# Attention heads in twos share a PSUM bank, the second head's matmul taking out the first's scores

### What is the reference?

```python
q = (xq @ Wq + bq).reshape(b, lq, h, dk).transpose(0, 2, 1, 3)
k = (xkv @ Wk + bk).reshape(b, -1, h, dk).transpose(0, 2, 1, 3)
v = (xkv @ Wv + bv).reshape(b, -1, h, dk).transpose(0, 2, 1, 3)
scores = jnp.einsum('bhqd,bhkd->bhqk', q, k) / jnp.sqrt(jnp.float32(dk))
scores = jnp.where(mask, scores, jnp.float32(-1000000000.0))
prob = jax.nn.softmax(scores, axis=-1)
out = jnp.einsum('bhqk,bhkd->bhqd', prob, v)
out = out.transpose(0, 2, 1, 3).reshape(b, lq, d)
return out @ Wo + bo
...
x = _L0_xattn_ref(x, ctx_1024, mask_bk0, mask_bf1, ...)   # self, cross, feed-forward
x = _L1_xattn_ref(x, ctx_1024, ctx_1024, mask_ik1, ...)   # cross, layer norm
```

### Which lines change?

A slot's head is taken in a new order: slots 0 and 1 are the first heads of pairs 0 and 1, slots 2 and 3 the second heads of the same pairs, and so on. A second head uses the bank of its first. The rows 0 to 47 of its keys' stack hold the first head's keys times -1, so that one matmul, adding onto the bank, takes out the first head's scores and adds its own. The bias, and for the second pass the maximum too, is handled by the same means. GpSimd makes the negated keys of the first eight heads; they go through an image of their own. Weights for values and outputs are permuted on the host to the new order of heads.

```diff
-IMG_WRITES = 16 * 2 * PARTS
-STACK_READS = 16 * 4
-STACK_PARTS = ((0, 2), (2, 5), (5, 8))
+IMG_WRITES = 16 * 3 * PARTS
+STACK_READS = 16 * 5
+STACK_PARTS = ((0, 2), (2, 6), (6, 8))
...
+def pair_of(slot):
+    return 2 * (slot // 4) + slot % 2
+
+def second(slot):
+    return slot // 2 % 2
+
 def head_of(slot):
-    return slot // 2 + (slot % 2) * PAIRS
+    return pair_of(slot) + second(slot) * PAIRS
...
# write_stacks (SyncE)
+                reached(sp, k_minus_set, a, 1, 1)
+                apart(sp, sp_passed)
+                for c, part in enumerate((0, 1, 0)):
+                    sp.dma_start(k_minus_img[a.p, c].rearrange("r j q -> j r q"), k_minus[:, part].bitcast(F32)
+                                 ).then_inc(img_written[a.p], 16)
# read_stacks (SyncE)
+                sp.dma_start(k_stack[a.p][0:HALF_ROWS, PAIRS + first:PAIRS + end, :].bitcast(F32),
+                             k_minus_img[a.p][:, :, j, :].rearrange("c r j q -> (c r) j q")).then_inc(sem_, 16)
# scores (TensorE)
-                              q_stack[b.p][0:STACK_ROWS, slot // 2, q * P:(q + 1) * P],
-                              k_stack[b.p][0:STACK_ROWS, head_of(slot), :], start=True, stop=True)
+                              q_stack[b.p][0:STACK_ROWS, pair_of(slot), q * P:(q + 1) * P],
+                              k_stack[b.p][0:STACK_ROWS, head_of(slot), :],
+                              start=(q == 0 and not second(slot)), stop=True, skip_group_check=True)
# scores_less_max (TensorE)
-                mm(ps_t[slot % 2][:], ident16[:], bias_c[c.p][:], start=True, stop=False, skip_group_check=True)
+                if not second(slot):
+                    mm(ps_t[slot % 2][:], ident16[:], bias_c[c.p][:], start=True, stop=False, skip_group_check=True)
# row_max (VectorE)
+                if second(slot):
+                    nc.vector.tensor_reduce(mx[b.p][:, :, h], ps_s[slot % 2][:].rearrange("p (t q) -> p t q", t=HALVES),
+                                            AXIS.X, ALU.max).then_inc(max_set, 2)
+                    return
# normalise (VectorE)
-                of = ps_d[q][:].rearrange("p (j t c) -> p j t c", t=2, c=32)
-                to = ctx_tok[:, q].rearrange("p (t j r) -> p j t r", t=2, r=HEAD)
-                by = rcp[:, q].rearrange("p (j t) -> p j t", t=2)
-                nc.vector.tensor_tensor(to, of[:, :, :, 0:HEAD], by[:, :, :, None].broadcast_to([P, PAIRS, 2, HEAD]),
+                of = ps_d[q][:].rearrange("p (s c) -> p s c", c=32)[:, :, 0:HEAD]
+                to = ctx_tok[:, q].rearrange("p (s r) -> p s r", r=HEAD)
+                nc.vector.tensor_tensor(to, of, rcp[:, q, :, None].broadcast_to([P, HEADS, HEAD]),
                                         ALU.mult).then_inc(normed, 1)
# hand_over (ScalarE)
-                for t_ in range(2):
-                    src = v_a[c.p][:, :, t_ * P:(t_ + 1) * P].rearrange("p m (j r) -> p m j r", r=HEAD)
-                    dst = v_c[c.p][:].rearrange("p m (j t) c -> p t m j c", t=2)[:, t_, :, :, 0:HEAD]
-                    out = nc.scalar.copy(dst, src)
...
+                nc.scalar.copy(v_c[c.p][:, :, :, 0:HEAD], v_a[c.p][:].rearrange("p m (s r) -> p m s r", r=HEAD)
+                               ).then_inc(handed, 1)
# lo_k (GpSimd)
+                reached(pool, k_lo, a, 1, 1)
+                apart(pool, pool_passed)
+                nc.gpsimd.tensor_scalar(k_minus[:], k_parts[:, :, 0, :].bitcast(F32), -1.0, None, ALU.mult
+                                        ).then_inc(k_minus_set, 1)
```

More of the change, by code:

```diff
@@ L67 @@
 ACT = mybir.ActivationFunctionType
+AXIS = mybir.AxisListType
 class Unit:
@@ L178, in build @@
         max_sign = sb("max_sign", [P, HEADS])
+        k_minus = sb("k_minus", [P, 2, TOKENS], F32R)
         xq = two("xq", [P, HALVES, TOKENS])
@@ L234, in build @@
         k_img = nc.dram_tensor("k_img", [2, PARTS, HEAD, PAIRS, HALVES, TOKENS], F32).ap()
+        k_minus_img = nc.dram_tensor("k_minus_img", [2, PARTS, HEAD, PAIRS, TOKENS], F32).ap()
         m_img = nc.dram_tensor("m_img", [2, 2, 2, PAIRS, TOKENS], F32).ap()
@@ L253, in build @@
         max_set, m_lo, rcp_set, normed = sem("max_set"), sem("m_lo"), sem("rcp_set"), sem("normed")
-        y_set, d_half_done, handed_v = sem("y_set"), sem("d_half_done"), sem("handed_v")
+        y_set, d_half_done = sem("y_set"), sem("d_half_done")
         d_done, ln_stats, ln_aggr, ln_gamma, ln_out = (
@@ L258, in build @@
         sums_out, ctx_out, handed, relu_done = sem("sums_out"), sem("ctx_out"), sem("handed"), sem("relu_done")
-        q_lo, k_lo, rstd_set = sem("q_lo"), sem("k_lo"), sem("rstd_set")
+        q_lo, k_lo, rstd_set, k_minus_set = sem("q_lo"), sem("k_lo"), sem("rstd_set"), sem("k_minus_set")
         dve_passed, pool_passed, sp_passed = sem("dve_passed"), sem("pool_passed"), sem("sp_passed")
@@ L499, in scores_less_max @@
                               k_stack[c.p][0:MAX_ROWS, head_of(slot), k * P:(k + 1) * P],
-                              q_stack[c.p][0:MAX_ROWS, slot // 2, :], start=False, stop=(k == HALVES - 1),
+                              q_stack[c.p][0:MAX_ROWS, pair_of(slot), :], start=False, stop=(k == HALVES - 1),
                               skip_group_check=True)
@@ L1074, in words @@
         return np.ascontiguousarray(mask).view(np.int32)
+    by_slot = np.concatenate([np.arange(HEAD) + HEAD * head_of(s) for s in range(HEADS)])
     ins = {
@@ L1083 @@
         "b1": columns(a["L0_xattn_b1"]), "b2": columns(a["L0_xattn_b2"]),
-        "bv0": a["L0_xattn_sbv"][None], "bv1": a["L0_xattn_cbv"][None],
+        "bv0": a["L0_xattn_sbv"][None, by_slot], "bv1": a["L0_xattn_cbv"][None, by_slot],
         "gamma": a["L1_xattn_gamma"][None], "beta": a["L1_xattn_beta"][None],
@@ L1090 @@
     sign[0:2, 0:PAIRS] = -1.0
+    sign[0:2, PAIRS:HEADS] = 1.0
     sign[2:4, PAIRS:HEADS] = -1.0
@@ L1093 @@
     for c in "qkvo":
-        ins[f"w{c}0"] = a[f"L0_xattn_sW{c}"]
-        ins[f"w{c}1"] = a[f"L0_xattn_cW{c}"]
-        ins[f"w{c}2"] = a[f"L1_xattn_W_{c.upper()}"].T
+        for s, w in enumerate((a[f"L0_xattn_sW{c}"], a[f"L0_xattn_cW{c}"], a[f"L1_xattn_W_{c.upper()}"].T)):
+            ins[f"w{c}{s}"] = w[:, by_slot] if c == "v" else w[by_slot] if c == "o" else w
     nc = bacc.Bacc("TRN2", target_bir_lowering=False, num_devices=1)
```

### Where does the old version spend its time?

How to read it: one execution, slowest core, us unless ns; L and a number is a source line. 1 busy time by engine, 2 the same in 40 slices (tenths; PEclk the granted TensorE clock), 3 DMA queues, 4 the chain that set the end, 5 groups by cost and what they waited for, 6 DMA issues and landing times.

```text
span 829.1 us, 18349 instructions
## 1 busy us (share of the span) xinstructions
PE 738.0 (89%) x5568; PEld 602.2 (73%) x5568; DVE 508.0 (61%) x2089; ACT 387.6 (47%) x764; POOL 150.9 (18%) x208
## 2 busy tenths in 40 slices
PE   2468949989799899999999999999999999999973
PEld 2356837877687677788888888888888877877752
DVE  5276827877667777737373645455464688777532
ACT  1424625565445555535353535444443555544630
POOL 3111501141211111202021111111010223230111
PEclk9969969999989999999999999999999999999995
DMA  3645654545665546625162535343352556554001
GB/s 101 168 139 156 171 164 145 164 131 174 198 190 167 182 132 181 162 83 158 68 177 65 174 88 161 84 150 109 122 141 90 167 159 185 174 150 130 30 26 38
DMA packets 103314, 113.10 MB, mean 136 GB/s; under 512 B 17296, under 2 KB 83856, under 8 KB 103152
## 3 DMA queue, kind: packets, MB, share of 16 engines
q1 hardware_dynamic: 99936, 106.73, 44.1%
q10 hardware_dynamic: 2464, 3.08, 1.2%
q0 software_dynamic: 848, 2.50, 0.8%
HBM read 67.45 MB, written 44.83 MB: 135 GB/s over the span
## 4 chain that ended last, share of the span: by engine, by line
PE 67%; DMA 15%; SPq 5%; DVE 4%; issue 4%; ACT 3%; POOL 2%; ACTq 0%; DVEq 0%; POOLq 0%
PE ps_a L436 12%; DMA k_img<-k_parts 10%; PE ps_s L470 9%; PE ps_t L498 7%; PE ps_t L496 7%; PE ps_o L513 7%; PE ps_d L581 7%; PE ps_d L570 7%; DMA q_stack<-q_img 4%; PE ps_d L545 3%; SPq L327 3%; SPq L346 2%; PE ps_d L552 2%; PE ps_d L532 1%; PE ps_d L524 1%
## 5 line engine op out<-in xcount | busy, mean ns | idle before, releaser
L713 DVE CUSTOM_DVE_ANT_0 ps_s<-ps_s,bias 128x256 f32<-128x256 f32 x768 | 305.8, 449 | 130.6 <-PE ps_s L470 130.3
L896 ACT ACTIVATE probs<-ps_t 128x512 f32<-128x512 f32 x384 | 226.0, 598 | 253.7 <-PE ps_t L498 248.8
L498 PE MATMUL ps_t<-q_stack,k_stack 100*128 100x256 f32 x768 | 229.7, 383 | 0.0
L470 PE MATMUL ps_s<-k_stack,q_stack 96*128 96x256 f32 x768 | 181.2, 321 | 51.4 <-DMA q_stack<-q_img 46.3
L470 PEld LDWEIGHTS ps_s<-k_stack,q_stack 96*128 96x128 f32 x768 | 125.8, 200 | 81.7 <-DMA q_stack<-q_img 29.7
L498 PEld LDWEIGHTS ps_t<-q_stack,k_stack 100*128 100x128 f32 x768 | 154.1, 201 | 10.4
L496 PE MATMUL ps_t<-bias_c,ident 128*128 128x512 bf16 x384 | 152.6, 397 | 1.1 <-ACT probs L896 1.0
L713 DVE DVE_READ_ACCUMULATOR2_ANT mx<- 128x1 f32 x768 | 107.4, 140 | 0.0
L513 PE MATMUL ps_o<-probs,v_c 128*32 128x256 f32 x1536 | 102.8, 385 | 0.0
L988 POOL TENSOR_TENSOR xq_parts<-xq,xq_parts 128x512 fp32r<-128x512 f32 x24 | 30.5, 1271 | 293.7 <-ACT xq_parts L856 248.1
L993 POOL TENSOR_TENSOR q_parts<-qf,q_parts 128x512 fp32r<-128x512 f32 x24 | 30.5, 1271 | 218.2 <-ACT q_parts L861 218.2
(11 more groups left out here) (96 smaller groups left out, 832.7 us busy)
## 6 DMA issues: line engine op xcount, KB each, us to landing
q_img<-q_parts SPq DMA_DIRECT2D x72, 256.0 KB
k_img<-k_parts SPq DMA_DIRECT2D x72, 256.0 KB
k_stack<-k_img SPq DMA_DIRECT2D x96, 144.0 KB, 3.1
q_stack<-q_img SPq DMA_DIRECT2D x96, 144.0 KB, 3.3
k_stack<-k_img SPq DMA_DIRECT2D x48, 96.0 KB, 2.3
q_stack<-q_img SPq DMA_DIRECT2D x48, 96.0 KB, 2.3
x_wait<-res SPq DMA_DIRECT2D x16, 256.0 KB, 2.1
xq<-x_wait SPq DMA_DIRECT2D x16, 256.0 KB, 3.4
```

The source lines that it names most:

```text
L470: last = mm(ps_s[slot % 2][:, q * TOKENS:(q + 1) * TOKENS], q_stack[b.p][0:STACK_ROWS, slot // 2, q * P:(q + 1) * P], k_stack[b.p][0:STACK ...
L498: last = mm(ps_t[slot % 2][:, k * TOKENS:(k + 1) * TOKENS], k_stack[c.p][0:MAX_ROWS, head_of(slot), k * P:(k + 1) * P], q_stack[c.p][0:MAX ...
L713: nc.vector.tensor_tensor_reduce(at, at, bias[b.p][:, q], 1.0, -HUGE, ALU.add, ALU.max, mx[b.p][:, q, h:h + 1]).then_inc(max_set, 1)
L896: nc.scalar.activation(probs[:, slot // 4 % 2, slot % 4], ps_t[slot % 2][:], ACT.Exp, scale=SCALE).then_inc(exp_done, 1)
```

### How fast was the old version?

| | before |
|---|---|
| time, median of 3 runs | 832.59 us (826.08 to 833.5) |
| span of the profiled execution | 829.1 us |
| PE busy | 738.0 us (89%) |
| PE weight loads busy | 602.2 us (73%) |
| DVE busy | 508.0 us (61%) |
| ACT busy | 387.6 us (47%) |
| POOL busy | 150.9 us (18%) |
| share of the chain that ended last: PE, DMA, SyncE's queue, DVE | 67%, 15%, 5%, 4% |
| mean granted TensorE clock | 0.959 |
| moved by DMA | 113.10 MB |

### What was predicted before the run?

TensorE was taken to bound the middle stage, the stacks' loop through device memory the 16 outer units. 832.6 less 15 (middle stage) and 2 (tail), plus 42 (3 us net in 14 outer units), gave about 857 us, range 826 to 882.

### What happened to the run time?

The edit cost 13.0% of the run time.

| | before | after |
|---|---|---|
| time, median of 4 runs | 833.05 us (826.08 to 834.14) | 939.94 us (937.85 to 940.52) |
| ratio to before | 1 | 1.130, 95% interval 1.125 to 1.135 |
| profiled execution: span | 829.1 us | 938.5 us (its own time 940.52 us) |
| PE busy | 738.0 us (89%) | 735.0 us (78%) |
| DVE busy | 508.0 us (61%) | 485.3 us (52%) |

What follows compares the result with a forecast made beforehand.

Steps and rivals of the forecast that it cites:

- savings: Fewer bias matmuls and reduces: 15 us in the middle stage, 2 us at the tail, 0.9 us in each of 14 outer units.
- negated keys' writes and fifth reads: Outer stages, 14 units: 2.5 to 3.5 us a unit for three added image writes, 0.4 us for the extra read's issue.
- middle group of four pairs: At slot 4 in 14 outer-stage units: four pairs instead of three to read, 0.6 us a unit.
- key projection, image writes, reads: Chain setting a unit's period in the first and last stages: TensorE slots 0 to 6, key projection, ScalarE, writes, reads.
- middle stage: About 300 to 663 us, TensorE busy nearly without a gap: fewer bias matmuls save 1.9 us a unit, 15 over eight.
- the tail: End of the kernel: the only gain counted for shorter VectorE work, 2 us in all.
- The single reduce: VectorE: one reduce over 512 columns at 0.6 us replaces two fused ones, about 4.6 us of VectorE a unit.

### Why the prediction failed: right direction, less than a quarter of the size

The forecast was 857 us with a range of 826 to 882, slower for the reason that added traffic lengthens the loop that feeds the stacks. The measured time is 940 us, 107 us more than before where 24 were forecast.

**The main cause.** The change made the loop through SyncE's queue and device memory longer in two ways, and that loop sets the pace in 16 of 24 units. (1) The middle group of stacks grew from three pairs to four, so that its reads may be issued only after slot 1 of the running step has been scored, and everything SyncE issues after it comes late. With that one line alone in the old kernel the time rose from 829.9 to 878.3 us, 48.4 us; with only the longer wait and the old groups by 27.9 us. (2) The negated keys' three writes and the fifth reads alone made 895.9 us, 66.0 us. Both together in the old kernel made 132.5 us, 18 us more than their sum, and beside them the savings took 25.6 us off again. The last two numbers are what is left over between runs, so that the sum closes by itself: 48.4 + 66.0 + 18.1 - 25.6 = 106.9.

| term | forecast, us | measured, us |
|---|---|---|
| negated keys' writes and fifth reads | 2.9 to 3.9 in each of 14 units, about 48 | 66.0 |
| middle group of four pairs | 0.6 in each of 14 units, about 8 | 48.4, of it 27.9 for the wait |
| both together, beyond their sum | nothing | 18 |
| savings | 15 + 2 + 0.9 in each of 14 units, about 30 | 25.6 beside the other parts |

**Where it was lost.** The traces cut at the first query image write of a step (the last column of the table is the time from the last cut to the end of the span), in us. "New groups" is the old kernel with the borders (0,2), (2,6), (6,8) alone, "traffic" the old kernel with the negated keys' writes and reads alone, "both" has the two; "savings" is the changed kernel without either, with the borders (0,2), (2,4), (4,8):

| kernel | to the cut of step 13 | eight middle steps | last three steps | rest |
|---|---|---|---|---|
| before | 348.9 | 308.8 | 80.3 | 91.1 |
| new groups | 377.8 | 319.9 | 86.3 | 94.0 |
| traffic | 396.9 | 309.3 | 93.4 | 94.2 |
| both | 433.1 | 327.6 | 101.0 | 98.5 |
| after | 421.4 | 321.8 | 99.0 | 96.2 |
| savings | 344.3 | 313.6 | 83.6 | 88.7 |

**The step that failed: the middle group was priced by its bytes alone.** The forecast gave the fourth pair 0.6 us at slot 4, the slot that needs the middle group. It read the diff's new group borders as a size, and did not follow them into the condition `2 * end`. That condition says when a group's part of the buffer may be overwritten: the last pass of the unit two before, which used the same buffer, must have scored so many slots, 12 now in place of 10, and slots 10 and 11 of that unit are scored in slots 0 and 1 of the running step. SyncE's waits show it: 19.6 us in 14 waits for the last pass before, 72.7 us in 23 waits after.

**With it the path was wrong.** The forecast saw the loop run through the key projection and ScalarE to the image writes. Before the change it did: SyncE waited for ScalarE's keys in 23 of 24 units. In the kernel after it did in 4, with only the longer wait in 7, with only the traffic in 14: SyncE itself had become the late link. The bias matmuls saved still helped, but by another way than the forecast's: the last pass came to its slot 11 sooner, and the middle group went out 2.1 to 2.2 us after slot 0 in the outer units of the kernel after, 3.0 to 3.1 us in most of them with both parts and no savings. Over the ten outer steps from the third to the twelfth, SyncE issued the first query write 15.7 us after slot 0 in the mean where it had been 11.9 us before the change, although the queries themselves held it up in only 2 of 24 units. The share of SyncE's queue in the chain that ended last went from 5% to 27%. The Trainium skill (DMA: Bandwidth & Descriptors, Anatomy of one DMA) states the rule behind it, in a section on transfers that GpSimd issues but of DMA engines as such: the DMA engines do not wait on semaphores, any such wait is made on the issuing sequencer before dispatch. The traces agree: the added 53 us of waiting stand on SyncE's queue, and the transfers behind it in program order move with it.

**What was right: the direction, and nearly the price of the traffic.** The forecast had the outer stages bound by "key projection, image writes, reads" and gave the added writes and reads 2.9 to 3.9 us a unit. With the traffic alone the twelve steps ahead of the middle ones grew by 4.0 us each, the last three by 4.4 us, the rest of the span by 3 us, and the middle stage stayed (308.8 and 309.3). So this term was somewhat too small both in its price and in its number of units.

**The middle stage went the other way.** It was to give back 15 us, 1.9 us a unit for eight bias matmuls of 0.23 us. It lost 13 us (308.8 to 321.8). The new groups alone lose 11 there (319.9): TensorE comes to slot 4 before the late middle group in each of these 8 steps (6.1 us), and its granted clock fell a little, from 1.00 to 0.995. Beside both parts the savings give 5.8 us (327.6 to 321.8). Even without the parts the stage didn't get shorter: TensorE was busy 8.7 us less there (297.8 against 306.5), at a granted clock of 0.984 in place of 1.00, and idle 13.4 us more, of it 7.8 us at slot 8 and 4.3 us for VectorE's maxima.

**The savings came out near their forecast, but not where it had them.** About 30 us were forecast and 25.6 measured beside the other parts (21.7 by the spans of the two profiled executions). The middle stage gave 5.8 of these 21.7 us where 15 were forecast. The rest of the span gave 15.9 us where the forecast had 12.6 and 2 for the tail, and that this came out about right is in part luck, for it came by the way just told and not by an earlier key projection. Without those parts they gave only 4.2 us (828.3 against 832.5, with groups (0,2), (2,4), (4,8)): as the two banks are shared here, both heads of two pairs are taken within four slots, so the borders of the groups must fall on even pairs, and the last group is then due by slot 8. TensorE waited for transfers 34 times there, 63.8 us in all, against 46.3 before, and 19 of the waits (18.9 us) were at slot 8. No run had the savings without any change of groups, so what they are worth by themselves stays open.

**VectorE.** The single reduce was estimated at 0.6 us and took 685 ns, against 2 x (454 + 142) = 1,192 ns for the two fused ones, so half a microsecond less for every second head. The Trainium skill (VectorE: DVE Perf Modes, The perf-mode tier table) lists `tensor_reduce` as having only the 1x mode; the run's 1.34 ns an element is of one shape alone and can't show which mode it was. The forecast counted 2 us of gain for the shorter VectorE work. The sign was wrong, for what counted was the waits: the dear heads now come two in a row, and TensorE waited 12.8 us for the maxima of the fused reduces in the kernel after, 16.0 us with the savings alone, 4.4 before.

### What carries over to other kernels?

When a change moves the borders of what is loaded in pieces, follow each border into every condition computed from it, the one that frees the buffer as well as the one that waits for the data: here the forecast's term for the size was 8 us in all, and two more slots to wait for alone cost 28 us. In a loop in which one queue issues all transfers in a fixed order, a wait added early in the order delays all that is issued after it, so price it by what stands behind it and not only by the engine that consumes the data. Before arithmetic is replaced by data sent through device memory, look whether that path has slack; here it had none in 16 of 24 units, and savings of 25.6 us stood against 132.5 us.

### What did the runs show that had not been expected?

**The waits lower the clock, and the same matmuls take longer.** The granted TensorE clock at the start of steps (start:end us and length, busy times, PEclk, DMA share, GB/s) in the kernel after, behind waits of 5.77, 3.61 and 5.51 us:

```profile
761.20:766.00 4.80, 4.74 (x21) 4.32 (x22) 3.05 (x12) 2.52 (x5) 0.00 (x0) 0.50 0.32 75
795.40:800.00 4.60, 4.57 (x20) 4.21 (x21) 3.06 (x12) 2.52 (x5) 0.00 (x0) 0.50 0.29 73
829.20:834.00 4.80, 4.74 (x21) 4.32 (x22) 3.06 (x12) 2.52 (x5) 0.00 (x0) 0.50 0.32 76
```

and in the kernel before, behind waits of 1.30 and 2.33 us:

```profile
700.30:705.00 4.70, 4.67 (x44) 4.02 (x48) 4.28 (x21) 2.81 (x6) 0.89 (x1) 1.00 0.80 207
284.30:289.00 4.70, 4.63 (x28) 4.00 (x28) 3.24 (x15) 2.50 (x5) 0.00 (x0) 0.69 0.87 231
```

After the longer waits the engine did about 21 matmuls in these stretches in place of 44, at the 1.2 GHz level. All 16 waits at slot 0 were over 3.5 us in the kernel after, and the granted clock of the 4.7 us behind them was 0.50 to 0.60 but for the first; in the kernel before 4 of the 16 were that long. Slots 0 and 1, for which the middle group waits, lie in just that stretch. The Trainium skill (TensorE: Matmul & The Clock Gate, HAM oscillation) describes this pattern, in which waits for transfers between bursts of matmuls make each burst start at the lower clock; the trace agrees, at 0.50.

How much of the time goes this way can be read roughly from TensorE's busy time, for the old kernel and its variants run the same 5,568 matmuls: 738.0 us before (mean granted clock 0.959), 755.1 us with the new groups (0.936), 752.8 us with the traffic (0.927), 774.9 us with both (0.916). The kernel after and the one with the savings alone also run the same 5,376: 735.0 us (0.899) against 706.8 us (0.936), which is why TensorE's busy time fell by only 3 us though half the bias matmuls were gone. Of the 131 us by which both parts lengthened the span, 37 are longer busy time and 94 idle time, and of the 18 us that they cost beyond their sum about 5 are busy time. So the larger part of the 18 is waiting; which wait it is no run separates.

**Equal writes take unequal times to issue.** On SyncE the three query image writes of a step take about 0.6 us each to issue (0.59 at 246.74). The three key image writes behind them, as large, take 1.2 to 1.5 us each, and of the three negated keys', half as large, the first two 1.1 to 1.3 us and the last 0.7 us (medians over 24 units of the kernel after). Single ones reach 1.4 us and more:

```profile
218.96 1.42 SPq L345
...
254.15 1.48 SPq L345
```

The three added writes hold SyncE for 3.47 us in that step (252.82), though they move half the bytes of the others each. What makes an issue longer stays open.
